# Moving the end-of-chunk work of a recurrence into its steps

### Which function is being tuned?

```python
h = jnp.maximum(_layernorm(x, axis=-1), 0.0)
def step(memory, token):
    h = jnp.concatenate([token, memory], axis=-1)
    h = gelu(h @ W1.T + b1)                # 1024 -> 1024
    proposed = h @ W2.T + b2               # 1024 -> 512
    g = sigmoid(proposed)
    memory = memory * (1.0 - g) + proposed * g
    return (memory, memory)
x = x + scan(step, zeros(8, 512), h over the tokens)
x = x + graph_layer(relu(_layernorm(x)))   # untouched: similarities, row-normalised K, K @ v @ W_O
```

### What was edited?

The end of a chunk goes. Its transposes are placed in 16 of the 64 steps of each chunk, one after each `fill` piece, and use bank 7 (`turn`) alone; `fill` keeps to bank 6, so its second piece waits until ScalarE has read (`fill_done`). Token parts are taken by ScalarE two steps and split by VectorE three steps after the first transpose; residual adds come two steps after. These and the normalisation pieces, now one per step from step 4 on, stand on VectorE between the last split of `hid` and the sum of the second products. `tok` has two buffers. The last quarter of a chunk's history is transposed in the next chunk. The loop's body is two chunks, written out on TensorE, ScalarE and VectorE (VectorE's was a short loop over steps before).

```diff
@@ -218,8 +218,8 @@
             xc = sb(tmp, "xc", [P, JT, D])
             xn = sb(tmp, "xn", [P, JT, D])
 
-            tok = [sb(tmp, f"tok_{n}", [P, KD, CH * B], F16) for n in ("hi", "lo")]
-            pre = sb(tmp, "pre", [P, 2, KH, (CH + 1) * B])
+            tok = [[sb(tmp, f"tok_{a}_{n}", [P, KD, CH * B], F16) for n in ("hi", "lo")] for a in range(2)]
+            pre = sb(tmp, "pre", [P, 2, KH, CH * B])
             hist = sb(tmp, "hist", [P, KD, CH * B])
             xo = sb(tmp, "xo", [P, JT, D])
...
-            FILLS = 2 * KH
-            PRE_T = (CH + 1) * B
-            pre_pieces = pre[:, :, :, :].rearrange("p a m t -> p (a m t)")
-            psum_flat = psum[:, :, :].rearrange("p a c -> p (a c)")
+            pre_now = [pre[:, a, :, :].rearrange("p (g m) t -> p g m t", g=NG) for a in range(2)]
+            turn = bank[7]
+
+            ROWS_AT = (1, 18, 34, 50)
+            ROWS_OF = (JT - 1, 0, 1, 2)
+            TOK_AT = {21: 0, 25: 1, 29: 2, 37: 3}
+            NORM_AT = 4
 
...
-                def take_tokens(n):
-
+                def take_tokens(n, k, into, ps):
+                    act.wait_ge(tok_ps_ready, n * KD + (k + 1))
+                    nc.scalar.activation(into[0][:, k, :], ps, ACT.Relu).then_inc(tok_hi_ready, 1)
+
+                for n in range(2):
+                    if n:
+                        act.wait_ge(fill_begun, 2 * FK)
                     for k in range(KD):
-                        act.wait_ge(tok_ps_ready, n * KD + k + 1)
-                        nc.scalar.activation(tok[0][:, k, :], bank[2 + k][:, :], ACT.Relu).then_inc(tok_hi_ready, 1)
-
-                take_tokens(0)
-                act.wait_ge(fill_ready, 1)
-                take_tokens(1)
+                        take_tokens(n, k, tok[n], bank[2 + k])
                 act.wait_ge(pre_ready, KH)
-                with act.Fori(0, NCH) as c:
-                    now_pre = pre[:, bass.ds(c % 2, 1), :, :].rearrange("p a (g m) t -> p (a g) m t", g=NG)
-
-                    act.wait_ge(tok_ready, (c + 2) * KD)
-                    act.wait_ge(xo_ready, c * JT + START)
-                    act.wait_ge(fill_done, c * CH + START)
-                    nc.scalar.activation(y_slots, now_pre[:, :, :, 0:B], ACT.Copy).then_inc(slots_written, 1)
-                    same_pre = act.snap(c % 2 * (KH * PRE_T))
-                    next_pre = act.snap((c + 1) % 2 * (KH * PRE_T))
...
-                    act.wait_ge(fill_ready, (c + 1) * FILLS + 1)
-                    take_tokens(c + 2)
+                act.wait_ge(tok_ready, 2 * KD)
+                nc.scalar.activation(y_slots, pre_now[0][:, :, :, 0:B], ACT.Copy).then_inc(slots_written, 1)
+                with act.Fori(0, NCH // 2) as pair:
+                    for a in range(2):
+                        for t in range(CH):
+                            now = act.snap(pair * (2 * CH) + (a * CH + t + 1))
+                            for g in range(NG):
+                                act.wait_ge(ysum_ready[g], now)
+                                nc.scalar.activation(hid[:, GT * g:GT * g + GT, 0, :], pre_sum[:, GT * g:GT * g + GT, :],
+                                                     ACT.Gelu, scale=inv_s12).then_inc(gelu_ready[g], 1)
+
+                            follows = (a, t + 1) if t + 1 < CH else (1 - a, 0)
+                            act.wait_ge(fill_done, pair * (2 * CH) + (a * CH + t + START))
+                            nc.scalar.activation(y_slots, pre_now[follows[0]][:, :, :, follows[1] * B:(follows[1] + 1) * B],
+                                                 ACT.Copy).then_inc(slots_written, 1)
+
+                            q = (t + CH - FK) % CH
+                            m, part = q // (CH // KH), q % (CH // KH)
+                            into = a if t < FK else 1 - a
+                            at = q // FK % 2 * FW + q % FK * FPIECE
+                            act.wait_ge(fill_begun, pair * (2 * CH) + (a * CH + t + 1 + 2 * FK))
+                            nc.scalar.activation(pre[:, into, m, part * FPIECE:(part + 1) * FPIECE],
+                                                 bank[6][:, at:at + FPIECE],
+                                                 ACT.Identity, bias=b1c[:, m:m + 1], scale=s2).then_inc(fill_done, 1)
+                            if t - 2 in TOK_AT:
+                                take_tokens(pair * 2 + (a + 2), TOK_AT[t - 2], tok[a], turn)
+                            for h in range(2):
+                                act.wait_ge(psum_read[h], now)
+                                nc.scalar.activation(factors[:, 2 * h:2 * h + 2, :, 1], prod[:, 2 * h:2 * h + 2, :],
+                                                     ACT.Tanh, scale=half_inv_s2).then_inc(operands_ready[h], 1)
+                                act.wait_ge(mem_new[h], now)
+                                nc.scalar.activation(mem[:, 2 * h:2 * h + 2, 0, :], new[:, 2 * h:2 * h + 2, :, NEW],
+                                                     ACT.Copy).then_inc(mem_ready[h], 1)
 
 
...
-                def split_tokens(n):
-
-                    for k in range(KD):
-                        dve.wait_ge(tok_hi_ready, n * KD + (k + 1))
-                        nc.vector.scalar_tensor_tensor(tok[1][:, k, :], bank[2 + k][:, :], 0.0, tok[0][:, k, :],
-                                                       ALU.max, ALU.subtract).then_inc(tok_ready, 1)
+                def split_tokens(n, k, into, ps):
+                    dve.wait_ge(tok_hi_ready, n * KD + (k + 1))
+                    nc.vector.scalar_tensor_tensor(into[1][:, k, :], ps, 0.0, into[0][:, k, :],
+                                                   ALU.max, ALU.subtract).then_inc(tok_ready, 1)
+
+                def give_rows(c, e):
+                    j = ROWS_OF[e]
+                    dve.wait_ge(xc_in[j], (c + 1) * 16)
+                    dve.wait_ge(x1_out, c * (16 * JT) + (16 * e + DMA_START))
+                    dve.wait_ge(rows_ps_ready, c * JT + (e + 1))
+                    nc.vector.scalar_tensor_tensor(xo[:, j, :], turn, INV_S2, xc[:, j, :],
+                                                   ALU.mult, ALU.add).then_inc(xo_ready, 1)
 
                 layer_norm(0)
-                split_tokens(0)
+                for k in range(KD):
+                    split_tokens(0, k, tok[0], bank[2 + k])
                 for m in range(KH):
                     dve.wait_ge(pre_ps_ready, m + 1)
-                    nc.vector.tensor_scalar(pre[:, 0, m, 0:CH * B], bank[2 + m % 4], S2, b1c[:, m:m + 1],
+                    nc.vector.tensor_scalar(pre[:, 0, m, :], bank[2 + m % 4], S2, b1c[:, m:m + 1],
                                             ALU.mult, ALU.add).then_inc(pre_ready, 1)
                 layer_norm(1)
-                split_tokens(1)
-
-                def step(now):
+                for k in range(KD):
+                    split_tokens(1, k, tok[1], bank[2 + k])
+
+                def step(now, between):
                     twice = dve.snap(now * 2)
 
                     def take_sum(g):
@@ -514,6 +527,7 @@
                     hid_rest(3, 0)
                     hid_rest(2, 1)
                     hid_rest(3, 1)
+                    between()
                     dve.wait_ge(hist_done, now)
                     sum_products(dve, 0, now)
                     difference(dve, 0, now)
@@ -529,24 +543,17 @@
                     dve.wait_ge(mem_new[1], now)
                     nc.vector.tensor_copy(addends[:, :, :, 2], new[:, :, :, NEW]).then_inc(mem_added, 1)
 
-                with dve.Fori(0, NCH) as c:
-
...
+                with dve.Fori(0, NCH // 2) as pair:
+                    for a in range(2):
+                        pieces = norm_pieces(pair * 2 + (a + 2))
+                        work = {NORM_AT + n: piece for n, piece in enumerate(pieces)}
+                        for t, k in TOK_AT.items():
+                            work[t + 3] = lambda k=k: split_tokens(pair * 2 + (a + 2), k, tok[a], turn)
+                        for e, t in enumerate(ROWS_AT):
+                            work[t + 2] = lambda e=e: give_rows(pair * 2 + a, e)
+                        for t in range(CH):
+                            step(dve.snap(pair * (2 * CH) + (a * CH + t + 1)), work.get(t, lambda: None))
+                give_rows(NCH, 0)
 
             @block.tensor
             def _(pe):
@@ -570,24 +577,55 @@
                                                        xn[:, j, k * P:(k + 1) * P], ident[:, :])
                         last.then_inc(tok_ps_ready, 1)
 
-                def fill(t, piece):
+                def fill(t, piece, x):
 
                     m, half, k = t // FK // 2, t // FK % 2, t % FK
                     at = piece * (FW // 2)
-                    for n, (w, x) in enumerate(PART_PAIRS):
-                        last = nc.tensor.matmul(bank[6 + half][:, at:at + FW // 2], w1t[w][:, k, m * P:(m + 1) * P],
```

(143 more changed lines are left out.)

### Where does the old version spend its time?

One profiled execution on the slowest core, in us unless ns is written; L12 is line 12 of the kernel. 1 busy time (PEld: TensorE's weight loads), 2 busy tenths in 40 slices (PEclk: granted clock), 3 DMA queues, 4 the chain that ended last, 5 costly groups with the idle time before them and its releaser, 6 DMA issues. The chain is left out here.

```text
span 6850.1 us, 352617 instructions
## 1 busy us (share of the span) xinstructions
PE 6256.5 (91%) x146088; PEld 5027.3 (73%) x146088; DVE 4767.3 (70%) x26672; ACT 2640.5 (39%) x11293; POOL 240.4 (4%) x1035
## 2 busy tenths in 40 slices
PE   5999999999999999999999999999997899999999
PEld 4888888888888888888888888888885455555555
DVE  6777777777777777777777777777775666566666
ACT  1444444444444444444444444444442333333333
POOL 0000000000000000000000000000000000000000
PEclk6555555555555555555555555555555999999999
DMA  1000000000000000000000000000002011101111
GB/s 63 4 22 4 22 4 22 4 22 4 22 22 4 22 4 22 4 22 4 22 4 22 4 22 4 22 22 4 22 4 73 22 35 35 35 29 35 38 38 35
DMA packets 64639, 141.33 MB, mean 21 GB/s; under 512 B 7360, under 2 KB 7360, under 8 KB 63168
## 3 DMA queue, kind: packets, MB, share of 16 engines
q1 hardware_dynamic: 63168, 119.57, 5.6%
HBM read 85.99 MB, written 33.55 MB: 17 GB/s over the span
## 5 line engine op out<-in xcount | busy, mean ns | idle before, releaser
L559 PEld LDWEIGHTS psum<-mem,w1m_hi 128*128 128x128 f16 x32768 | 1838.2, 104 | 508.1 <-DVE mem L398 453.1
L559 PEld LDWEIGHTS psum<-hid,w2t_hi 128*128 128x128 f16 x32768 | 1853.0, 104 | 425.1 <-DVE hid L501 409.1
L559 PE MATMUL psum<-mem,w1m_hi 128*128 128x24 bf16 x32768 | 1938.4, 182 | 238.5 <-DVE mem L398 186.0
L559 PE MATMUL psum<-hid,w2t_hi 128*128 128x24 bf16 x32768 | 1986.9, 182 | 149.3 <-DVE hid L501 53.7
L559 PE MATMUL psum<-hid,w2t_lo 128*128 128x24 bf16 x32768 | 1966.2, 181 | 2.7 <-issue 2.6
L559 PE MATMUL psum<-mem,w1m_lo 128*128 128x24 bf16 x32768 | 1917.7, 181 | 0.0
L559 PEld LDWEIGHTS psum<-hid,w2t_lo 128*128 128x128 f16 x32768 | 1877.0, 105 | 3.3 <-issue 3.0
L559 PEld LDWEIGHTS psum<-mem,w1m_lo 128*128 128x128 f16 x32768 | 1850.2, 105 | 0.0
L338 ACT ACTIVATE hid<-pre_sum 128x16 f32<-128x16 f32 x4096 | 794.8, 216 | 1097.4 <-DVE pre_sum L494 1065.3
L494 DVE TENSOR_REDUCE pre_sum<-psum 128x16 f32<-128x64 f32 x4096 | 804.8, 222 | 421.3 <-PE psum L559 397.9
L501 DVE TENSOR_TENSOR hid<-hid 128x16 f32<-128x16 f32 x8192 | 951.1, 170 | 2.1
(11 more groups left out here) (210 smaller groups left out, 6999.1 us busy)
## 6 DMA issues: line engine op xcount, KB each, us to landing
xa<-in_x SPq DMA_DIRECT2D x72, 256.0 KB, 4.6
rows_l<-x SPq DMA_DIRECT2D x9, 2048.0 KB, 8.8
xc<-in_x SPq DMA_DIRECT2D x64, 256.0 KB, 4.2
x<-xo SPq DMA_DIRECT2D x64, 256.0 KB, 3.5
xr<-x SPq DMA_DIRECT2D x64, 256.0 KB, 2.7
out<-o SPq DMA_DIRECT2D x64, 256.0 KB, 2.1
adj_sb<-in_adj SPq DMA_DIRECT2D x1, 4096.0 KB, 13.3
adj_m<-in_adj SPq DMA_DIRECT2D x1, 4096.0 KB, 21.0
```

Source lines behind the costliest of these rows:

```text
L559: last = nc.tensor.matmul(banks[m // per][:, at:at + W], w[i][:, k, m * P:(m + 1) * P], parts[:, k, :, :], start=first and m % per == 0 an ...
```

### How fast was the old version?

| what | value |
|---|---|
| median of 3 runs | 6850.31 us (6847.86 to 6861.11) |
| profiled execution | 6852.74 us, span 6850.1 us |
| busy share of the span | TensorE 91%, its weight loads 73%, VectorE 70%, ScalarE 39% |
| start of the first and the fourth residual add of the first chunk | 436.4 us, 438.4 us |
| start of the last of the 64 residual adds (16 chunks) | 5242.5 us |
| granted TensorE clock, 400 to 433.3 us (steps) | 0.50 |
| granted clock, 433.3 to 442 us (end of a chunk) | 0.88 |
| granted clock, 5350 to 6850 us (graph layer) | 0.99 |
| VectorE per chunk: 4 statistics, 4 normalised tiles, 4 splits, 4 residual adds, each | 0.694, 0.555, 0.689, 0.742 us |

### Did it help?

Change in run time: -2.4%.

The kernel after takes 6685.41 us (median of 4 runs, 6683.64 to 6687.23) against 6855.71 us before on the same chip: ratio 0.9757, 95% interval [0.9745, 0.9769], 170.3 us less. The spans of the profiled executions differ by 6850.1 - 6685.5 = 164.6 us.

What follows compares the result with a forecast made beforehand. The prediction took the recurrence's ring of dependent 4.82 us steps, plus 11.8 us per chunk outside steps, as the bound. 6850 - 189 + 25 (spill) + 25 (jumps) = about 6711, say 6715 us, range 6650 to 6770.

Steps and rivals of the forecast that it cites:

- the main term: At each chunk's end, transposes, splits and residual adds stand alone: 8.0 of 11.8 us per chunk, 189 us removable in all.
- the ring of dependent steps: Inside the recurrence, each step chains TensorE products, VectorE sums, Gelu, residual splits, second products and update, repeating every 4.82 us.
- The normalisation term: Between steps, normalisation pieces make up most of the rest of 11.8 us per chunk beyond the 8.0 at its end.
- The spill: In the steps' gaps, moved transposes and VectorE pieces only nearly fit: 1 to 2 us per chunk, 25 us in all.
- The length of a transpose: On TensorE, 0.146 us each near the higher clock level, estimated 0.26 to 0.29 us at 0.50, nearly fitting one gap.
- The jump: At the loop's end, once per two chunks, waits on issue come into the open: about 7 x 3.5 = 25 us.
- The clock: In steps holding transposes, a higher granted clock would pull the time below the forecast; no size, chance one in six.

### Why was the prediction right, and which of its terms were off?

**The direction and the main term held.** The forecast was 6715 us, 6650 to 6770; measured were 6685.4 us. It said that work at the end of each chunk stood alone on the ring of dependent steps. The kernel before took 12.98 us from the last step of a chunk to the first of the next, the kernel after takes 4.82 us at eight of the fifteen crossings and 7.65 us at the seven where the loop jumps: 102.5 of the 159.5 us by which the recurrence became shorter up to its last step. That is the main cause of the measured 170 us. With the transposes, splits and adds of the chunk end left out of the kernel before, it ran 77.1 us faster (6772.3 against 6849.4 us) with every jump in place. There a crossing, from the last step of a chunk to the first of the next, still took 4.0 us more than a step, before 8.16 us. So this work alone was 4.2 us of what the forecast put down to it; the rest, the jump and the handing over between the engines, came into the open. The kernel after has the handing over inside the last step, and a crossing without a jump costs nothing there.

**The normalisation term held.** It was taken to be most of the 3.8 us per chunk outside the crossing. With these pieces alone moved into the gap ahead of the second products, the kernel before ran in 6810.3 us, 39 us less, or 2.4 us a chunk. Of these, 32 us are found in the steps away from a chunk's edges.

**The spill was next to nothing.** The prediction allowed 25 us for transposes and VectorE pieces that only nearly fit their gaps. The mean of the steps away from a chunk's edges is 4.818 us, no more than the 4.82 us of a step without pieces before. The higher clock hides a little of it: the steps away from a chunk's edges that lie wholly at 0.50 take 4.828 us, 0.01 us more, at most 0.01 x 59 x 16 = 9 us by estimate. A residual add in its gap, on VectorE's timeline of the kernel after:

```profile
446.82 0.76 DVE L514 TENSOR_TENSOR hid<-hid 128x16 f32<-128x16 f32 x7
447.70 0.75 DVE L488 SCALAR_TENSOR_TENSOR xo<-psum,scl,xc 128x512 f32<-128x512 f32 x1
448.37 0.21 DVE L373 TENSOR_REDUCE prod<-psum 128x16 f32<-128x64 f32 x1
```

The sum of the second products follows without idle time: 0.75 us filled the 0.69 us that the engine had idled. With further transposes in 36 more steps of every chunk the time did not rise either (6658.3 us). This term was 16 to 25 us too large, most of the 30 us between forecast and result.

The length of a transpose was misread on the way. The sixteen that took 2.34 us were taken to be near the higher level and a single one at 0.50 to last 0.26 to 0.29 us. But they lie at both levels: the first four start 0.21 us apart, at 0.50, the later ones 0.11 us apart, at 1.00. In the steps of the kernel after, a transpose at 0.50 lasts 0.42 us, longer than the 0.40 us for which the weight loads waited for hid before. TensorE's timeline there shows why it fits all the same: the product behind it starts after 0.30 us, while it still runs.

```profile
533.52 0.42 PE L600 MATMUL psum<-ident,xn 128*128 128x128 f32 x1
533.82 0.20 PE L566 MATMUL psum<-hid,w2t_hi 128*128 128x24 bf16 x1
```

**The jump was sized a little too high.** It was put at 3.5 us, seven times. The seven crossings with a jump cost 2.83 us over a step, 20 us in place of 25. TensorE's timeline shows 2.87 us of idle on issue at the first of them, up to 3.38 us at the others. The Trainium skill, page "Runtime: NRT & Kernel Launch", section "Instruction fetch mechanics", says: "Branching breaks sequential prefetch." The trace agrees as far as it goes: of the crossings of the kernel after only those at the end of the body have this wait. The jump was not a separate gain before: with two chunks in the body and the chunk ends kept, 6837.3 us, only 12 us went. With the end work left out as well, the same edit took 18.5 us (6772.3 to 6753.8 us).

**The clock rose, and it gave little.** The forecast gave one chance in six to a higher granted clock in steps with transposes, outside its sum, and expected it to pull the time lower, without a size. This chance was too small. The clock rose: in the kernel after, 256 steps with transposes have a mean granted clock of 0.68, the 752 others inside a chunk 0.54. That it pulls the time lower held, by little. The 38 steps at the full level take 4.75 us on the mean, the 731 at 0.50 take 4.83 us. TensorE's timeline in a stretch at 1.00, with a transpose of 0.28 us and the wait behind it:

```profile
441.86 0.28 PE L612 MATMUL psum<-ident,hist 128*128 128x128 f32 x1
...
442.30 0.19 PE L566 MATMUL psum<-hid,w2t_hi 128*128 128x24 bf16 x1 [0.17 <-DVE hid L514]
```

The products of a step have 24 columns and a weight load each. From the first start to the last, 64 of them take 1.69 us here (442.30 to 443.99) and 1.78 us at 0.50 (403.76 to 405.54), 27 and 28 ns apiece. The Trainium skill, page "TensorE: Matmul & The Clock Gate", section "Wait — 56ns, not 53.3ns?", states a floor of about 25 ns from start to start however few columns a product has; the trace agrees with its 27 and 28 ns. With transposes in most steps the clock of the recurrence went from 0.57 to 0.75, and 27 us were all that this brought. In the kernel after the clock of the recurrence is 0.57, before 0.51; with the 0.08 us between the two levels an estimate is 0.06 / 0.50 x 0.08 x 1023 steps = 10 us.

**The balance.** Leaving out the end work gives 77 us and the gap for normalisation 39 us. Writing out two chunks gives 18.5 us once the end work is gone. By the traces, crossings without that work and with two chunks in the body still cost 1.83 us without a jump and 3.94 us with one, against 0.00 and 2.83 us in the kernel after, which writes the next chunk's first slot inside the last step: 8 x 1.83 + 7 x 1.11 = 22 us. Together these are 156 of 170 us. What the other 14 us are was not isolated; the higher clock, 10 us by the estimate above, and the shorter first steps of a chunk are candidates. VectorE's waits on issue ahead of the sums of the first products, 19.1 us before and 2.3 us after, are no further one: with the normalisation pieces alone moved into the gap they are gone, so they are part of the 39 us.

### What carries over to other kernels?

In this ring of dependent steps, work that stood alone between iterations was on the ring (4.2 of the 8.16 us of a crossing went with it alone), and it was nearly free inside a step, where each piece is about as long as the idle time of its engine there (0.75 us in a gap of 0.69 us): read those gaps per engine, not the busy shares. Take the first hand-over of the next iteration into the last step as well, since leaving out the work alone still left 1.8 us at each crossing without a jump. A jump that ran beside other work comes into the open when that work goes (half the jumps were worth 12 us with the work in place and 18.5 us without it), so write out more iterations at the same time.

### What was not expected of the hardware?

The higher clock was not granted in the stretch with the larger busy share. In a stretch of plain steps TensorE is busy for 94% (37.72 of 40 us) and the granted clock is 0.50; in a stretch of two steps with transposes it is busy for 87% (7.87 of 9 us) and the clock is 1.00. The rows, from the busy times by stretch of the kernel after:

```profile
398.00:438.00 40.00, 37.72 (x1111) 33.31 (x1108) 28.78 (x196) 17.39 (x86) 1.78 (x8) 0.50 0.02 4
440.50:449.50 9.00, 7.87 (x257) 7.04 (x253) 6.95 (x45) 3.71 (x19) 0.45 (x2) 1.00 0.02 4
```

The normalisation pieces behind a step cost far less in VectorE's written-out code than between its short loops: all moved pieces together cost 21 us there, the normalisation pieces alone 39 us in the kernel before. That is not so for a statistic (0.05 us against 0.07 us). The trace shows where a part of it lay: five times a chunk, once behind the piece that gathers the statistics and four times behind a chain of three small operations, VectorE idled on issue before the next sum, 19.1 us in all, in the kernel after with its pieces behind the step 2.3 us. That the loops are the reason was not tried by itself.
